# First attention: the pass for the row maxima runs 12 head steps ahead of the exponentials in place of 16

### Which function is being tuned?

```python
def _L0_xattn_ref(qkv, y):
    N_HEADS = 16
    bs, width, length = qkv.shape
    ch = width // N_HEADS
    q = qkv.reshape(bs * N_HEADS, ch, length)
    k = v = y.reshape(bs * N_HEADS, ch, -1)
    scale = 1.0 / math.sqrt(math.sqrt(ch))
    weight = jnp.einsum('bct,bcs->bts', q * scale, k * scale)
    weight = jax.nn.softmax(weight.astype(jnp.float32), axis=-1)
    a = jnp.einsum('bts,bcs->bct', weight, v)
    return a.reshape(bs, -1, length)

x = x + _L0_xattn_ref(_layernorm(x, axis=-1), ctx_2048)
```

### What was edited?

The number of steps of `pass_a` ahead of the exponentials becomes a constant of its own, STEPS = 12, where it was AHEAD x I = 16. The prologue has 12 steps in place of 16 and every later `pass_a` is issued four steps later relative to `pass_e`. `turn_m` and `turn_v` keep their places in TensorE's order, and VectorE's own order is untouched.

```diff
         AHEAD = 2
+        STEPS = 12
...
                 turn_v(0, 0, 0, 0)
-                for t in range(AHEAD):
-                    for i in range(I):
-                        for gp in range(2):
-                            pass_a(t, 0, t, i, gp)
-                        if t == 1 and i == 1:
-                            turn_m(0, 0, 1)
+                def scores_for_maxima(step, gp):
+                    t, i = divmod(step, I)
+                    pass_a(t, t // QUAD, t % QUAD, i, gp)
+
+                for step in range(STEPS):
+                    for gp in range(2):
+                        scores_for_maxima(step, gp)
+                    if step == I + 1:
+                        turn_m(0, 0, 1)
...
                         for g in range(G):
                             pass_e(t, r, s, i, g)
-                            if g % 2 == 1 and t + AHEAD < NT:
-                                pass_a(t + AHEAD, (t + AHEAD) // QUAD, (t + AHEAD) % QUAD, i, g // 2)
+                            if g % 2 == 1 and I * t + i + STEPS < I * NT:
+                                scores_for_maxima(I * t + i + STEPS, g // 2)
```

### Where does the old version spend its time?

One profiled execution on the slowest core, in us unless ns is written; L12 is line 12 of the kernel. 1 busy time (PEld: TensorE's weight loads), 2 busy tenths in 40 slices (PEclk: granted clock), 3 DMA queues, 4 the chain that ended last, 5 costly groups with the idle time before them and its releaser, 6 DMA issues. The chain is left out here.

```text
span 3579.2 us, 73284 instructions
## 1 busy us (share of the span) xinstructions
PE 2930.8 (82%) x23331; PEld 2203.1 (62%) x23363; DVE 2082.2 (58%) x4917; ACT 1470.1 (41%) x3335; POOL 672.8 (19%) x674
## 2 busy tenths in 40 slices
PE   1999999996886674599956659859549999999999
PEld 0344444444765332467644548748349999999999
DVE  7899999973643677521355511364655555555554
ACT  0677777784222332223323316414143333333332
POOL 3122222100011665030310150354500000000000
PEclk9999999998998898599977579979879999999999
DMA  6133333315111100311230024322030000000000
GB/s 187 37 103 104 104 104 104 103 44 169 29 26 32 27 21 7 109 58 62 67 126 1 19 93 145 115 82 73 2 106 1 6 6 6 6 0 6 6 6 7
DMA packets 220434, 206.73 MB, mean 58 GB/s; under 512 B 44227, under 2 KB 200544, under 8 KB 220278
## 3 DMA queue, kind: packets, MB, share of 16 engines
q1 hardware_dynamic: 211062, 179.57, 16.8%
q0 software_dynamic: 9216, 25.12, 2.1%
HBM read 130.17 MB, written 79.04 MB: 58 GB/s over the span
## 5 line engine op out<-in xcount | busy, mean ns | idle before, releaser
L683 DVE TENSOR_REDUCE l0a_mx<-l0a_ps_a 128x4 f32<-128x1024 f32 x512 | 597.0, 1216 | 58.8 <-PE l0a_ps_a L559 52.3
L648 ACT ACTIVATE l0a_pr<-l0a_ps_e 128x512 f32<-128x512 f32 x1024 | 534.3, 600 | 116.3 <-PE l0a_ps_e L570 116.1
L3332 DVE SCALAR_TENSOR_TENSOR l3f_sg<-l3f_sg,l3f_wt,l3f_ps_u 128x96 f32<-128x96 f32 x1024 | 253.0, 309 | 305.5 <-ACT l3f_sg L924 305.5
L924 ACT ACTIVATE l3f_sg<-l3f_ps_g 128x384 f32<-128x384 f32 x256 | 125.9, 492 | 568.2 <-PE l3f_ps_u L837 567.9
L570 PE MATMUL l0a_ps_e<-l0a_q,l0a_k 128*128 128x256 bf16 x2048 | 325.1, 277 | 4.9 <-ACT l0a_pr L648 4.9
L837 PE MATMUL l3f_ps_g<-l3e_gate,l3f_xt 128*128 128x384 f32 x1536 | 315.9, 340 | 0.0
L837 PE MATMUL l3f_ps_u<-l3e_up,l3f_xt 128*128 128x384 f32 x1536 | 309.2, 335 | 0.0
L837 PE MATMUL l3f_ps_y<-l3e_down,l3f_ht 128*128 128x256 f32 x1536 | 306.0, 295 | 1.2 <-DVEq L989 1.2
L586 PE MATMUL l0a_ps_m<-l0a_pr,l0a_v 128*20 128x256 f32 x4096 | 272.4, 384 | 0.1
L837 PEld LDWEIGHTS l3f_ps_u<-l3e_up,l3f_xt 128*128 128x128 f32 x1536 | 270.9, 188 | 0.0
L570 PEld LDWEIGHTS l0a_ps_e<-l0a_q,l0a_k 128*128 128x128 bf16 x2048 | 146.4, 98 | 196.6 <-ACT l0a_pr L648 129.0
(11 more groups left out here) (534 smaller groups left out, 5336.3 us busy)
## 6 DMA issues: line engine op xcount, KB each, us to landing
l0a_q<-l0a_qs SPq DMA_DIRECT2D x128, 96.0 KB
l0a_k<-l0a_ks SPq DMA_DIRECT2D x128, 96.0 KB
slots_in<-zero SPq DMA_DIRECT2D x1, 10240.0 KB, 33.1
l2e_xi<-slots_in SPq DMA_DIRECT2D x80, 128.0 KB, 2.0
slots_out<-l2e_yo SPq DMA_DIRECT2D x80, 128.0 KB, 1.7
l3w_raw<-l_grouped SPq DMA_DIRECT2D x16, 384.0 KB, 3.7
wbuf<-in_L_ffn_W_dram SPq DMA_DIRECT2D x4, 1408.0 KB, 12.6
l0a_o_rows<-l0a_raw SPq DMA_DIRECT2D x128, 40.0 KB
```

Source lines behind the costliest of these rows:

```text
L648: nc.scalar.activation(pr[(i % 2) * G + g][:], ps_e[n % EB][:], ACT.Exp).then_inc(e_done, 1)
L683: nc.vector.tensor_reduce(mx[t % 2][:, :, 2 * gp:2 * gp + 2, i].rearrange("p c g -> p g c"), ps_a[gp][:], AX.X, ALU.max).then_inc(a_free, 1)
L924: nc.scalar.activation(sg[g % 2][:], ps_g[g % 2][:, 0:W], ACT.Silu).then_inc(sems.sg_ready, 1)
L3332: c.step(nc.vector.scalar_tensor_tensor(h[:, cols], sg[:, cols], w.wt[u][:, k:k + 1], ps[:, cols], ALU.mult, ALU.mult))
```

### What were the times without the change?

| what | value |
|---|---|
| median of 3 runs | 3580.45 us (3579.28 to 3581.85) |
| time of the profiled execution | 3580.95 us |
| its span | 3579.2 us |
| PE, PEld busy | 2930.8 us (82%), 2203.1 us (62%) |
| DVE, ACT, POOL busy | 2082.2 us (58%), 1470.1 us (41%), 672.8 us (19%) |
| 320 to 400 us (in the first attention): PE, DVE, ACT, POOL busy | 79.80, 75.60, 63.10, 15.93 of 80.00 us |
| the reductions to maxima, L683 | 512 x 1216 ns, 597.0 us |
| the exponentials, L648 | 1024 x 600 ns, 534.3 us |
| mean granted TensorE clock | 0.912 of full speed; 1.00 from 80 to 800 us |

### What did the forecast say?

VectorE was taken to bound the prologue, TensorE the middle; 7.6 us saved against 5.6 us of waits gave -2.0 us, about 3578.4 us. The stated forecast was 3578.0 us, range 3571.0 to 3586.0 us.

### What happened to the run time?

About level: a run takes 0.19% more time than it did.

| | before | after |
|---|---|---|
| median | 3579.88 us (3578.25 to 3583.37, 20 runs) | 3585.63 us (3582.86 to 3612.76, 20 runs) |
| ratio, 95% interval | | 1.0019 [1.0010, 1.0028] |
| profiled execution: time, span | 3580.95, 3579.2 us | 3584.04, 3582.3 us |
| PE, DVE, ACT busy | 2930.8, 2082.2, 1470.1 us | 2932.7, 2086.7, 1469.3 us |
| 320 to 400 us: PE, DVE, ACT busy | 79.80, 75.60, 63.10 of 80 us | 78.43, 73.46, 61.86 of 80 us |

The changed kernel is slower by 5.75 us in the medians, a small loss that is clear of the noise. One of its 20 executions took 3612.76 us at a mean granted clock of 0.872, where the 19 others took 3582.86 to 3589.09 us at 0.909 to 0.913; there is no trace of it, and what slowed it is open. The last row marks off the first attention. Its start is the same place in both kernels, after nine head steps, and the four steps saved come after it.

A forecast was written before the change was run, and what follows sets the result against it.

The forecast's parts named there:

- The prologue shrinks: Prologue of the first attention, paced by VectorE's reductions: four steps of 2.28 us fall away, 9.1 us less.
- the end gives 1.5 us back: End of the first attention: four steps of 2.45 us become middle steps of 2.83 us, 1.5 us more.
- TensorE waits at every turn: Turn of the maxima, once a tile: TensorE stands still some 0.18 us, 31 times, 5.6 us more.
- the signal: Between the split's end on VectorE and TensorE's weight load at the turn: an estimated 0.15 us.
- The split takes 0.43 us: VectorE's split of the maxima after step 4's reductions: ends at 393.50 us, the turn's weight load having started at 393.47.
- The reciprocal moves to step 1: Reciprocal on VectorE, each tile: moves from step 5 to step 1 and finds the same slack; no cost.
- the strongest way to slower: Reciprocal's backlog on VectorE delays every tile's split 0.6 us: 18.6 against 7.6 us, 3591.5 us; slower by over 0.2%: chance 0.13.
- Nothing on the clock: TensorE's clock in the first attention: the prediction states no change and has no term for it.

### Why was the prediction wrong?

The forecast was 3578.0 us, 2 us less than the 3579.9 us of before, no change to speak of; measured were 3585.63 us, 5.75 us more. That lies at the upper end of the stated range, 3571.0 to 3586.0 us, but on the other side of the kernel before. The main cause: the split of the maxima on VectorE, which now stands directly ahead of the turn on TensorE, takes 1.9 us and not 0.4 us in six of the 32 tiles, because its first operation is held until an operation of GpSimd ends (1.67 us instead of 0.18 us). TensorE sets the pace and stands still for it. With GpSimd's work moved away, and nothing else, the changed kernel took 3574.5 us, 11.1 us less.

- **The prologue shrinks by 4 x 2.28 = 9.1 us, and the end gives 1.5 us back.** Right. From the first split of the maxima, at the same place in both kernels, to the first product of `pass_e` it is 5.6 us (87.00 to 92.57 us) after 14.6 us (86.73 to 101.33 us), 9.0 us less. Over four executions the stretch to the second copy of turned maxima is 24.55 us on average after 34.23 us, 9.7 us less: the 0.7 us more go with the slow first products of `pass_e`, a stretch that lasts 8.9 to 12.9 us from one execution of the changed kernel to another and lasted 12.9 us in the one trace of before, so they may be chance. The last turned maxima come 22.15 us after those before them where it was 20.8 us, 1.35 us more. With 13 steps ahead, where nothing waits, the kernel took 3573.7 us, a gain of 6.5 us for three quarters of the change.
- **TensorE waits at every turn, some 0.18 us, 5.6 us in all.** The mechanism was right and the term too large for ordinary tiles: the idle time before the turn's weight load went from 0.21 to 0.31 us, and such a tile from 22.67 to 22.74 us, 29 x 0.07 = 2.0 us from the second copy of turned maxima on. No run shows the 0.15 us that the forecast had for the signal: the weight load starts 0.05 us after the split's end, and with the forecast's own 0.03 us that makes 0.08 us.
- **The split takes 0.43 us and ends at 393.50 us, 0.03 us after the turn had started.** This is the step that failed. It took the length of the split from one tile. The trace of the kernel before had the range: 32 operations, shortest 176 ns, median 185 ns, longest 1675 ns. As long as the turn came five steps later nobody waited for the long ones, and such a tile cost 0.28 us more; with one step of distance it costs 1.48 us more, so six of them bring 6 x (1.48 - 0.28) = 7.2 us. In five more tiles the operation takes about 0.3 us beside the end of a GpSimd cast, and the tile 22.85 to 22.90 us: 0.6 us in all.
- **The reciprocal moves to step 1 and finds the same slack.** Right: the first two turns behind the prologue, at 110.88 and 133.60 us, wait 0.31 us like the later ones, and the first reciprocal comes only at 147.28 us. So the strongest way to slower named the wrong engine: the sum for a late split was there (0.6 us in every tile, 18.6 us), but the split is late through GpSimd, in few tiles and by more.
- **Nothing on the clock.** Missed. The forecast took 1.00 of full speed in the whole stage for given. The granted clock fell to half (1.2 GHz) behind 7 of the 24 waits of 1.79 us in four executions, and nowhere else in this stage, each time for 1.4 to 2.9 us more in the next tile: 13 us in four executions, 3.3 us on average.

The sum with the measured terms is -9.7 + 1.35 + 2.0 + 7.2 + 0.6 + 3.3 = +4.8 us. The attention is 746.3 us on average over the four traces, 4.8 us above the 741.5 us of the one trace of before, so the sum closes there. The medians differ by 5.75 us. The last microsecond isn't assigned: the remainder outside the attention was 2839.9 to 2842.1 us in the four executions and 2839.4 us in the one of before, and no run says why.

That the operation is held by GpSimd's is shown by the run that moved GpSimd's work and by the ends, which coincide in all six tiles (365.43 and 365.37 us in one). How it is held, no run here took apart. The Trainium skill, "SBUF — State Buffer", § Who interferes with whom, describes a pair of ports that VectorE and GpSimd share: whoever issues first has it for the whole instruction, the other is blocked, and `tensor_scalar` is among the operations that can claim it while `tensor_reduce` is not. The trace agrees as far as durations show it: the 0.18 us operation waits out a 2.12 us one that had begun 0.51 us earlier, and a reduction takes 1.22 us beside GpSimd's operations as without them.

### What carries over to other kernels?

Before shortening the distance between a producer and its consumer, read the longest duration of the producer and not its mean or one instance: an operation that is off the path can be held by a neighbour for many times its length and hardly show in the time (here 1.7 us of 3580). A distance is a number of steps, and the last step taken can be the one that costs: 12 steps ahead lost 5.75 us where 13 gained 6.5 us. And a short operation of VectorE on which TensorE waits shouldn't stand beside long GpSimd work; where GpSimd's order is free, moving it cures that as well as a longer distance does (3574.5 us with GpSimd's work moved, 3573.7 us with one step more).

### What did the runs show of the hardware?

- A 0.18 us `tensor_scalar` of VectorE on SBUF took 1.67 us beside a running 2.12 us `tensor_tensor` of GpSimd, in six tiles of the kernel before and of the changed kernel alike, and 0.33 us when it met the last 0.28 us of a 1.04 us cast. In that meeting the following two-input operation began together with GpSimd's next `tensor_tensor`; it kept its 0.22 us, and GpSimd's took 2.22 us instead of 2.13.
- A single gap of 1.5 us between TensorE's products (a wait of 1.79 us before the weight load) in a stream that is otherwise dense was followed by a fall of its clock from 2.4 to 1.2 GHz in 7 cases of 24. Gaps of up to 0.2 us at the same place, in the run with GpSimd's work moved, were followed by none. The stretches of 4 us behind them show a granted clock of down to 0.50. The Trainium skill, "TensorE: Matmul & The Clock Gate", § HAM oscillation — how this bites in real kernels, describes a kernel whose waits of about 3 to 5 us for DMAs between its groups of matmuls let the clock fall each time. The trace agrees that an idle gap can bring the clock down, and differs in the length: here 1.5 us did it, in fewer than a third of the cases.
